# Cross attention: projections as three products of float32r parts, with a ring of eight q, k chunks

### What does this kernel compute?

```python
def _L1_xattn_ref(x, latents, mask, ...):       # x: the context, latents: the tokens
    h, d = (16, 64)
    xn = layernorm(x, ln_x_g, ln_x_b)
    ln = layernorm(latents, ln_l_g, ln_l_b)
    q = (ln @ Wq).reshape(b, m, h, d).transpose(0, 2, 1, 3)
    kv = jnp.concatenate([xn @ Wkv, ln @ Wkv], axis=1)
    ...
    qn = rmsnorm(q, qn_g) * scale
    kn = rmsnorm(k, kn_g)
    sim = jnp.einsum('bhid,bhjd->bhij', qn, kn)
    sim = jnp.where(padded_mask[:, None, None, :], sim, max_neg)
    attn = jax.nn.softmax(sim.astype(jnp.float32), axis=-1).astype(sim.dtype)
    out = jnp.einsum('bhij,bhjd->bhid', attn, v)
    ...
    return out @ Wout + bout
```

### What does the change do?

Weights of the three projections are loaded in one tile, `w_raw`, and split at the start of the stage in two float32r parts; the normalised, transposed activations `nT` are split in two parts by GpSimd, for each sample, and kept for four samples (this replaces the copy `nT2`). Each projection is the sum of three float32r matmuls. The q, k chunks are kept in a ring of eight in place of two times six. The output `oT` and the squares `sq` reuse the raw weights' memory. The mask lies with one sample on each partition, and a column of the identity, read as broadcast, picks the sample's row in the matmul that adds it.

```diff
+        nTp = [sb(f"nT_part{n}", [D, 4, 2, S], F32R) for n in range(2)]
+        w_p = [sb(f"w_part{n}", [D, 3 * INNER], F32R) for n in range(2)]
+        oT = K.w_raw[:, 0:2 * INNER].rearrange("p (b c s) -> p b c s", b=2, c=C)
+        sq = K.w_raw[:, 2 * INNER:3 * INNER].rearrange("p (b n) -> p b n", b=2)
...
+        RING = 8
+        qk = sb("qk", [S, RING, 512])
...
-        mask8 = sb("mask8", [1, NB, S], mybir.dt.uint8)
-        mrow = sb("mask_row", [128, NB, S], BF16)
-        onesr = sb("ones_row", [128, S], BF16)
+        mask8 = sb("mask8", [NB, S], mybir.dt.uint8)
+        mrow = sb("mask_rows", [128, S], BF16)
...
@@ GpSimd, in each sample's turn
+                    if c == 1 and live(t - 1, NB):
+                        i, b = t - 1, (t - 1) % 2
+                        wait(pool, nT_s, i + 1)
+                        wait(pool, v_p, (i - 3) * 4)
+                        nc.gpsimd.tensor_copy(nTp[0][:, i % 4], nT[:, b]).then_inc(nTh_s, 1)
+                        wait(pool, nTh_s, i + 1)
+                        nc.gpsimd.tensor_tensor(nTp[1][:, i % 4], nT[:, b], nTp[0][:, i % 4].bitcast(F32), ALU.subtract
+                                                ).then_inc(nTp_s, 1)
...
-                i, b = t - 2, p
-                if live(i, NB):
-                    wait(pool, v_p, (i - 1) * 4)
-                    nc.gpsimd.tensor_copy(nT2[:, b], nT[:, b]).then_inc(nT2_s, 1)
@@ VectorE, once
+            for n in range(3):
+                c = slice(INNER * n, INNER * n + INNER)
+                dve.wait_ge(wh_s, n + 1)
+                nc.vector.tensor_tensor(w_p[1][:, c], K.w_raw[:, c], w_p[0][:, c].bitcast(F32), ALU.subtract).then_inc(w_s, 1)
...
-            nc.vector.tensor_scalar(mrow[0:1], mask8[:], -1.0, 1e30, ALU.add, ALU.mult).then_inc(prep, 1)
+            nc.vector.tensor_scalar(mrow[0:NB], mask8[:], -1.0, 1e30, ALU.add, ALU.mult).then_inc(prep, 1)
@@ VectorE, before it writes nT
-                        wait(dve, qk_p, (i - 1) * NC)
-                        wait(dve, nT2_s, i - 1)
+                        wait(dve, nTp_s, i - 1)
@@ ScalarE, once
+            for n in range(3):
+                c = slice(INNER * n, INNER * n + INNER)
+                nc.scalar.copy(w_p[0][:, c], K.w_raw[:, c]).then_inc(wh_s, 1)
+            act.wait_ge(w_s, 3)
@@ ScalarE, before it copies a q, k chunk from PSUM
-                        wait(act, tq_p, (i2 - 1) * NC)
-                        nc.scalar.copy(qk[:, b2, c], proj[c % 2][:]).then_inc(raw_s, 1)
+                        wait(act, tq_p, i2 * NC + c + 1 - RING)
+                        nc.scalar.copy(qk[:, (i2 * NC + c) % RING], proj[c % 2][:]).then_inc(raw_s, 1)
@@ TensorE
+            pe.wait_ge(w_s, 3)
+
+            def product(dst, i, src, c0):
+
+                for k, (m, n) in enumerate(((0, 0), (0, 1), (1, 0))):
+                    last = nc.tensor.matmul(dst, nTp[m][:, i % 4, src], w_p[n][:, c0:c0 + 512],
+                                            start=(k == 0), stop=(k == 2))
+                return last
...
-                                             onesr[:], mrow[:, i4, :].unsqueeze(1).to_broadcast([128, 2, S]),
+                                             K.identb[:, i4:i4 + 1].to_broadcast([128, S]),
+                                             mrow[:].unsqueeze(1).to_broadcast([128, 2, S]),
...
-                            wait(pe, nT_s, i2 + 1)
+                            wait(pe, nTp_s, i2 + 1)
...
-                        nc.tensor.matmul(proj[c % 2][:], nT[:, b2, src], w[:, c0:c0 + 512], start=True, stop=True
-                                         ).then_inc(qk_p, 1)
+                        product(proj[c % 2][:], i2, src, c0).then_inc(qk_p, 1)
...
-                            nc.tensor.matmul(proj[n % 2][:], nT2[:, b4, src], K.wkv1[:, c0:c0 + 512],
-                                             start=True, stop=True).then_inc(v_p, 1)
+                            product(proj[n % 2][:], i4, src, c0).then_inc(v_p, 1)
```

More of the change, by code:

```diff
@@ L109, in load_later @@
                  A["L1_xattn_" + w].rearrange("(p o) -> p o", o=1))
-    load(K.wx1_in, K.wq1[:], A["L1_xattn_Wq"])
-    load(K.wx1_in, K.wkv1[:], A["L1_xattn_Wkv"])
+    load(K.wx1_in, K.w_raw[:, 0:INNER], A["L1_xattn_Wq"])
+    load(K.wx1_in, K.w_raw[:, INNER:3 * INNER], A["L1_xattn_Wkv"])
     load(K.wx1_in, K.wout[:], A["L1_xattn_Wout"].rearrange("(c p) d -> p c d", p=128))
@@ L139, in load_stage @@
     K.qg = sb("qg_scaled", [128, 1])
-    K.wq1 = sb("wq1", [D, INNER])
-    K.wkv1 = sb("wkv1", [D, 2 * INNER])
+    K.w_raw = sb("w_raw", [D, 3 * INNER])
     K.wout = sb("wout", [128, INNER // 128, D])
@@ L1162, in cross_attention @@
     NC = 6
-    QK = [(1, K.wq1, 0), (1, K.wq1, 512), (1, K.wkv1, 0), (1, K.wkv1, 512), (0, K.wkv1, 0), (0, K.wkv1, 512)]
-    V = [(1, INNER), (1, INNER + 512), (0, INNER), (0, INNER + 512)]
+    KV = INNER
+    QK = [(1, 0), (1, 512), (1, KV), (1, KV + 512), (0, KV), (0, KV + 512)]
+    V = [(1, KV + INNER), (1, KV + INNER + 512), (0, KV + INNER), (0, KV + INNER + 512)]
     QK_AT = {0: 0, 1: 1, 3: 2, 4: 3, 6: 4, 7: 5}
@@ L1192, in cross_attention @@
         nT = sb("nT", [D, 2, 2, S])
-        nT2 = sb("nT2", [D, 2, 2, S])
-        sq = sb("sq", [S, 2, 512])
+        nTp = [sb(f"nT_part{n}", [D, 4, 2, S], F32R) for n in range(2)]
+        w_p = [sb(f"w_part{n}", [D, 3 * INNER], F32R) for n in range(2)]
+        oT = K.w_raw[:, 0:2 * INNER].rearrange("p (b c s) -> p b c s", b=2, c=C)
+        sq = K.w_raw[:, 2 * INNER:3 * INNER].rearrange("p (b n) -> p b n", b=2)
         ss = sb("ss", [S, NC, 8])
@@ L1197, in cross_attention @@
         rs = sb("rs", [S, NC, 8])
-        qk = sb("qk", [S, 2, NC, 512])
+        RING = 8
+        qk = sb("qk", [S, RING, 512])
         v = sb("v", [S, 2, 2, INNER])
@@ L1206, in cross_attention @@
         probT = sb("probT", [S, 4, 4, S])
-        oT = sb("oT", [128, 2, C, S])
         r = sb("r", [S, 2, D])
-        mask8 = sb("mask8", [1, NB, S], mybir.dt.uint8)
-        mrow = sb("mask_row", [128, NB, S], BF16)
-        onesr = sb("ones_row", [128, S], BF16)
+        mask8 = sb("mask8", [NB, S], mybir.dt.uint8)
+        mrow = sb("mask_rows", [128, S], BF16)
         Bk = K.bank
@@ L1214, in cross_attention @@
         proj, pT_b, tq_b, score, o_b = Bk[1:3], Bk[3], Bk[4], Bk[5:7], Bk[7]
-        mask_in, prep, prep2, mzero = sem("mask_in"), sem("prep"), sem("prep2"), sem("mask_zero")
+        mask_in, prep, mzero = sem("mask_in"), sem("prep"), sem("mask_zero")
         stat, agg, veps_s, rst, zn_s = sem("stat"), sem("agg"), sem("veps"), sem("rst"), sem("zn")
-        n_p, nT_s, nT2_s = sem("n_ps"), sem("nT"), sem("nT2")
+        n_p, nT_s, nTh_s, nTp_s = sem("n_ps"), sem("nT"), sem("nT_part0"), sem("nT_parts")
+        wh_s, w_s = sem("w_part0"), sem("w_parts")
         qk_p, sq_s, ss_s, ssm_s, rs_s, qk_s = sem("qk_ps"), sem("sq"), sem("ss"), sem("ssm"), sem("rs"), sem("qk")
@@ L1236, in _ @@
         def _(sp):
-            sp.dma_start(mask8[:], K.A["mask_BxS2_bf1"].rearrange("(o b) s -> o b s", o=1)).then_inc(mask_in, 16)
+            sp.dma_start(mask8[:], K.A["mask_BxS2_bf1"]).then_inc(mask_in, 16)
         @block.gpsimd
         def _(pool):
-            nc.gpsimd.memset(mrow[:].rearrange("p b s -> p (b s)").bitcast(F32), 0.0).then_inc(mzero, 1)
-            nc.gpsimd.memset(onesr[:], 1.0).then_inc(prep2, 1)
+            nc.gpsimd.memset(mrow[:].bitcast(F32), 0.0).then_inc(mzero, 1)
             pool.wait_ge(K.wx1_in, K.n_in[K.wx1_in.name])
-            pool.wait_ge(prep2, 1)
             def body(t, p):
@@ L1256, in body @@
                             wait(pool, raw_s, i * NC + (c + 1))
-                            nc.gpsimd.tensor_tensor(qk[:, b, c].rearrange("s (h d) -> s h d", h=8),
-                                                    qk[:, b, c].rearrange("s (h d) -> s h d", h=8),
+                            nc.gpsimd.tensor_tensor(qk[:, (i * NC + c) % RING].rearrange("s (h d) -> s h d", h=8),
+                                                    qk[:, (i * NC + c) % RING].rearrange("s (h d) -> s h d", h=8),
                                                     rs[:, c].unsqueeze(2).to_broadcast([S, 8, DH1]), ALU.mult
                                                     ).then_inc(qkg_s, 1)
+                    if c == 1 and live(t - 1, NB):
[6 more added lines that the diff above has]
+                                                ).then_inc(nTp_s, 1)
                     if c == 0:
@@ L1329, in body @@
                             wait(dve, pv_p, (i4 - 1) * 8)
-                            src, c0 = V[n][0], V[n][1] - INNER
+                            src, c0 = V[n][0], V[n][1] - KV - INNER
                             nc.vector.tensor_copy(v[:, b4, src, c0:c0 + 512], proj[n % 2][:]).then_inc(v_c[0], 1)
@@ L1336, in body @@
                         wait(dve, raw_s, i * NC + (c + 1))
-                        nc.vector.tensor_tensor(qk[:, b, c].rearrange("s (h d) -> s h d", h=8),
```

(17 more changed lines are left out.)

### What did one profiled run look like?

One profiled execution on the slowest core, in us unless ns is written; L12 is line 12 of the kernel. 1 busy time (PEld: TensorE's weight loads), 2 busy tenths in 40 slices (PEclk: granted clock), 3 DMA queues, 4 the chain that ended last, 5 costly groups with the idle time before them and its releaser, 6 DMA issues. The chain is left out here.

```text
span 1818.9 us, 35653 instructions
## 1 busy us (share of the span) xinstructions
PE 1604.2 (88%) x11762; PEld 1111.0 (61%) x11788; DVE 1397.9 (77%) x3466; ACT 1133.7 (62%) x2917; POOL 1025.1 (56%) x1348
## 2 busy tenths in 40 slices
PE   5999997599999767748999999999999999998565
PEld 3666665477777556725666666666666666666332
DVE  3777774666676589958889889889889888886686
ACT  3877783345445323337777777777777777775485
POOL 2455444156565435567667666666666666650287
PEclk9999998799999879979999999999999999999655
DMA  7200000000000000000000000000000000000000
GB/s 200 67 2 2 2 2 1 1 1 1 1 1 0 1 1 1 1 0 1 1 1 1 1 2 2 1 1 1 2 1 1 2 1 2 1 1 1 4 23 23
DMA packets 25896, 16.42 MB, mean 9 GB/s; under 512 B 4617, under 2 KB 25073, under 8 KB 25586
## 3 DMA queue, kind: packets, MB, share of 16 engines
q1 hardware_dynamic: 25714, 14.14, 2.9%
HBM read 12.04 MB, written 2.10 MB: 8 GB/s over the span
## 5 line engine op out<-in xcount | busy, mean ns | idle before, releaser
L1419 ACT ACTIVATE e_prob<-psum,e_neg_max 128x256 f32<-128x256 f32 x512 | 236.0, 473 | 193.1 <-DVE e_neg_max L1304 131.3
L1252 POOL TENSOR_TENSOR e_rs<-e_ssm,minus_half 128x8 f32<-128x8 f32 x192 | 339.9, 1771 | 16.0
L1304 DVE TENSOR_REDUCE e_neg_max<-psum 128x2 f32<-128x512 f32 x256 | 163.0, 679 | 75.1 <-PE psum L1497 75.1
L796 POOL TENSOR_TENSOR c_hid_part<-wg,c_hid_part 128x512 fp32r<-128x512 f32 x112 | 144.8, 1295 | 118.5 <-ACT c_hid_part L853 117.7
L1250 POOL TENSOR_SCALAR e_ssm<-e_ss 128x8 f32<-128x8 f32 x192 | 58.6, 305 | 252.7 <-DVE e_ss L1324 252.6
L1538 PEld LDWEIGHTS psum<-ident,e_qk 128*128 128x128 f32 x768 | 93.6, 141 | 128.2 <-issue 120.9
L1514 PE MATMUL psum<-ident,e_prob 128*128 128x128 f32 x1024 | 161.9, 281 | 7.9 <-DVE e_probT L1310 7.7
L371 ACT ACTIVATE a_prob<-psum,a_neg_max 128x128 f32<-128x128 f32 x512 | 139.9, 393 | 19.1 <-DVE a_neg_max L307 19.1
L1318 DVE TENSOR_SCALAR e_prob<-e_prob,e_rden 128x256 f32<-128x256 f32 x512 | 146.9, 351 | 4.5
L1497 PE MATMUL psum<-e_kT,e_qT 64*128 64x256 f32 x1024 | 145.8, 403 | 0.0
L1514 PEld LDWEIGHTS psum<-ident,e_prob 128*128 128x128 f32 x1024 | 112.7, 141 | 53.3 <-issue 53.0
(11 more groups left out here) (275 smaller groups left out, 3921.2 us busy)
## 6 DMA issues: line engine op xcount, KB each, us to landing
ctx_tok<-in_ctx SPq DMA_DIRECT2D x4, 512.0 KB, 8.2
out_dram<-f_xo SPq DMA_DIRECT2D x32, 64.0 KB, 1.5
x_tok<-in_x SPq DMA_DIRECT2D x4, 448.0 KB, 6.7
wkv<-in_L_xattn_Wkv SPq DMA_DIRECT2D x1, 1024.0 KB, 6.6
expert_of<-in_c_expert_of SPq DMA_DIRECT2D x1, 704.0 KB, 6.2
wg<-in_L_ffn_w_gate SPq DMA_DIRECT2D x1, 704.0 KB, 4.8
wu<-in_L_ffn_w_up SPq DMA_DIRECT2D x1, 704.0 KB, 5.9
wd<-in_L_ffn_w_down SPq DMA_DIRECT2D x1, 704.0 KB, 6.9
```

What stands on the lines that cost most here:

```text
L796: nc.gpsimd.tensor_tensor(hidp[1][:, n % PARTS], hid[:, n % RING], hidp[0][:, n % PARTS].bitcast(F32), ALU.subtract).then_inc(hl_s, 1)
L1252: nc.gpsimd.tensor_tensor(rs[:, c], ssm[:, c], K.half[:, 0:8], ALU.pow).then_inc(rs_s, 1)
L1304: nc.vector.tensor_reduce(neg_max[:, b4, h0:h0 + 3:2], score[odd][:].rearrange("q (h k) -> q h k", h=2), AX, ALU.max, negate=True).then_in ...
L1419: last = nc.scalar.activation(prob[:, b4, h], score[odd][:, 256 * n:256 * n + 256], ACT.Exp, bias=neg_max[:, b4, h:h + 1], accum_out=den[: ...
```

### What were the times without the change?

| what | value |
|---|---|
| time, median of 3 runs | 1820.4 us |
| profiled execution: its own time, its span | 1820.64 us, 1818.9 us |
| PE busy over the span | 1604.2 us (88%) |
| VectorE (DVE) busy | 1397.9 us (77%) |
| ScalarE (ACT) busy | 1133.7 us (62%) |
| GpSimd (POOL) busy | 1025.1 us (56%) |
| granted TensorE clock, mean of the span | 0.936 |
| cross attention, from 780 to 1690 us: PE, DVE, ACT, POOL busy | 873.06, 767.05, 643.71, 572.23 us of 910 |
| the same stretch: granted clock | 0.99 of full speed |

### Did it help?

Faster: a run takes 0.58% less time than it did.

The changed kernel took 1809.85 us (median of four runs, 1809.38 to 1810.76) against 1820.41 us for the kernel before: a ratio of 0.9942, with a 95% interval of 0.9930 to 0.9954. It is 10.6 us faster. The profiled execution has a span of 1807.6 us, against 1818.9.

The account below looks back on a forecast made before the run. The prediction took TensorE to bound cross attention: 0.17 us saved per projection, 1.7 us a sample, 54 us in all, less about 6 us taken back, from 1820.41 us to 1772 us, range 1760 to 1795 us.

Parts of the forecast that it names:

- TensorE bounds the stage: Cross attention, 780 to 1690 us: PE busy 99.46 of 100 us in the steady stretch, against 87.14 for VectorE.
- nearly all of the saving is on the path: Cross attention's ten projections per sample: 1.7 us saved a sample, 54 us in all, nearly all on the path.
- a product saves 0.17 us: Each 512-column projection in cross attention: float32 takes 0.86 us, three float32r parts 0.69 us as in the experts.
- The feared 0.92 us per product: Rival: float32r products between float32 transposes and scores take 0.92 us, kernel about 1840 us; chance of slower 0.06.
- VectorE's share would rise from 0.87 to about 0.93: Cross attention: six per cent off the stage lifts VectorE's busy share, so some of its in-order waits will show.
- in-order waits, with the pipeline's ends, would cost some 6 us: Cross attention: about 6 us taken back, for VectorE's waits and first and last samples not bounded by PE.
- a gain of 48 us: Whole kernel: 54 us from the projections with about 6 us taken back, giving 1772 us.
- the start of the stage is a wash: Stage start: 1.72 us memset wait and 2.28 us mask arithmetic shrink; weight copies and subtractions add 4 to 5 us.
- GpSimd has room for its subtraction: Cross attention: one more GpSimd subtraction a sample, estimated at 0.65 us; at 67% busy it has room.
- the ring of eight does not bind: Ring of q, k chunks: each chunk overwrites one whose transposes PE issued before the new projection; no cost expected.

### Why was the prediction wrong?

The main cause of the measured outcome: VectorE already set the pace together with TensorE before the change. The period of a sample is a loop, 21.7 us of nearly unbroken VectorE work (busy 21.0) and 5.4 us of TensorE between VectorE's last copy and the next sample's first scores. The change shortened the ten products, with the transposes ahead of them, by 1.5 us per sample, but only one of the ten lies in the 5.4 us. The loop fell by 0.15 us there and by 0.27 us where VectorE had waited for TensorE, 0.41 us a period; the rest turned into TensorE's waits for VectorE, which grew from 0.55 to 1.67 us per sample. Three measurements show it. Leaving out one of each product's three matmuls, 2.3 us of TensorE work, gave 0.32 us per sample. Leaving out half of the output projection, 0.9 us in the stretch between VectorE's last copy and the scores, gave 0.91. And with VectorE given less to do (three of four scalings of the probabilities left out) and the copies that TensorE waits for put first, in the kernel before and in the changed one, the period was 26.55 and 25.02 us with TensorE full: there the change gave 1.53 us per sample and 41.7 us in all, where it gave 10.6 as made.

Point by point:

- That TensorE bounds the stage, from a busy share of 99.46%, so that nearly all of the saving is on the path: this is the step that failed. The kernel before had 27.10 us per sample against 26.55 with TensorE truly full, so 0.55 us of waits, and only 0.14 us of them showed as idle time. A matmul's records outlast its turn (1.02 us of records for a 0.86 us turn), which covers short waits. The Trainium skill has a warning near this (Perfetto Trace Analysis, Identifying the Most-Contended Engine): matmul busy share is not a good measure of how close a kernel is to roofline, because pipelined instructions look smaller in the trace. This case agrees that the share misleads, but the other way: here it looked fuller than the engine was.
- That a product saves 0.17 us, because in the experts it takes 0.69 us in place of 0.86: the number is nearly right, partly by luck. A product takes 0.79 us here and saves 0.07 by itself; another 0.08 comes from the four transposes ahead of it, which the prediction had not counted. By whole periods it is 0.15 us. The feared 0.92 us per product did not come.
- That VectorE's share would rise from 0.87 to about 0.93 and that in-order waits, with the pipeline's ends, would cost some 6 us: the sign was right and the size was not. The prediction left a gain of 48 us and 10.6 were measured; as the period hardly fell, VectorE's share went only from 0.88 to 0.89. VectorE had 3.3 us a sample free before the change (27.10 less 21.00 and 2.83), but 2.3 us of it was a single wait for the first scores, in a loop with TensorE, and could not be used.
- That the start of the stage is a wash: right to half a microsecond (4.6 us to the first statistics, against 4.1). But the filling of the pipeline, from the stage's start to the first output projection, became 2.5 us longer, which was not foreseen. TensorE waited there once for GpSimd's split of the activations, with 2.6 us idle; that is not shown to be the cause. With VectorE relieved and its order changed the filling took 110.5 us both with and without the split, so VectorE's work has a part in it. Its chain was not followed.
- That GpSimd has room for its subtraction (0.73 us, estimated at 0.65) and that the ring of eight does not bind: both held with VectorE relieved, where the changed kernel ran at 25.02 us a sample with TensorE full. They were not tried by themselves.

### What carries over to other kernels?

When the busiest engine of a software pipeline is near 100% and the second near 90%, as here, follow one period round before pricing a saving. Find the one long wait of the second engine; then see which work of the first engine lies between the second's last result before that wait and the result that ends it. Only a saving in that stretch was paid in full here (0.91 us for 0.9). Work taken off the second engine was not: 2.7 us less gave 0.51, since the first engine still waited for single copies. An idle gap that recurs once per sample is no slack if it is a leg of the loop. The copies that free a PSUM bank (the memory for TensorE's results) belong ahead of work whose result is needed later, but moving work changes what it meets on other engines, so its price has to be read again.

### What did the runs show of the hardware?

In the changed kernel with only VectorE's order of work altered, a VectorE scaling of 128 by 256 float32 elements, median 0.349 us, took 1.18 us when it began at 1299.34, 0.01 us after GpSimd's multiplication of two SBUF operands (1299.33, 1.04 us). It ended 0.15 us after GpSimd's, as if it had done most of its work only when that was over, and GpSimd's took no longer than elsewhere (1.04 us). Its row in that kernel's timeline:

```profile
1299.34 1.18 DVE L1326 TENSOR_SCALAR e_prob<-e_prob,e_rden 128x256 f32<-128x256 f32 x1
```

The Trainium skill describes this (SBUF — State Buffer, Who interferes with whom): a tensor_scalar can enter a mode that takes the port pair shared with GpSimd; whichever issues first holds the pair for its whole instruction, and the other fully blocks. The trace agrees in who waited; that this instruction was in such a mode is not shown by it. It cost that kernel 0.83 us per sample.

The price of a product of three float32r matmuls showed partly in its neighbour: the transposes before it took 0.41 us in place of 0.49. The start-to-start time of the product alone (0.79 us in place of 0.86) would have given half of the saving.
